# Tokens stage of an attention and mixture-of-experts kernel: gates applied to the silu outputs, the second layer summed in PSUM

**Profiler page.** The page is one execution under the profiler, slowest core; times in us unless marked ns, Lnnn a source line. Parts: engine busy times, 40 slices in busy tenths (PEclk is TensorE's granted clock), DMA queues, the critical chain, the costliest instruction groups (busy, mean ns, idle before and its releaser), DMA issues. The chain is left out here.

```text
span 4294.6 us, 62611 instructions
## 1 busy us (share of the span) xinstructions
PE 3970.0 (92%) x21474; PEld 2638.7 (61%) x21474; DVE 2641.0 (61%) x3663; ACT 2556.8 (60%) x2754; POOL 107.7 (3%) x60
## 2 busy tenths in 40 slices
PE   4998889949999999999999999999999999999956
PEld 3666666626666666666666666666666666666634
DVE  4665556566666666666666666666666666666512
ACT  1333333226767777677677776767767777777720
POOL 0111111100000000000000000000000000000000
PEclk9999999969999999999999999999999999999977
DMA  5333333335454445544444555444554544455437
GB/s 166 118 117 119 109 108 118 113 86 115 104 108 102 100 98 113 111 103 104 102 100 104 113 105 108 102 102 97 110 112 103 106 102 100 99 113 110 88 94 237
DMA packets 258368, 474.57 MB, mean 111 GB/s; under 512 B 67974, under 2 KB 156934, under 8 KB 251910
## 3 DMA queue, kind: packets, MB, share of 16 engines
q1 hardware_dynamic: 249832, 465.07, 46.1%
q10 hardware_dynamic: 8448, 8.39, 0.6%
HBM read 154.95 MB, written 116.00 MB: 63 GB/s over the span
## 5 line engine op out<-in xcount | busy, mean ns | idle before, releaser
L677 ACT ACTIVATE sb_probs<-ps_attention 128x1024 f32<-128x1024 f32 x2048 | 1969.9, 1027 | 933.0 <-PE ps_attention L722 880.2
L722 PE MATMUL ps_attention<-sb_qa,sb_ka 128*128 128x512 f32 x4096 | 1316.0, 402 | 4.4 <-DMA sb_qb<-sb_shift_lo 4.4
L722 PE MATMUL ps_attention<-sb_qb,sb_kb 114*128 114x512 f32 x4096 | 1289.8, 396 | 0.0
L722 PEld LDWEIGHTS ps_attention<-sb_qa,sb_ka 128*128 128x128 f32 x4096 | 756.9, 190 | 375.4 <-issue 217.7
L734 PE MATMUL ps_attention<-sb_probs,sb_v_ones 128*32 128x512 f32 x8192 | 942.5, 595 | 0.0
L722 PEld LDWEIGHTS ps_attention<-sb_qb,sb_kb 114*128 114x128 f32 x4096 | 776.4, 190 | 180.3
L734 PEld LDWEIGHTS ps_attention<-sb_probs,sb_v_ones 128*32 128x32 f32 x8192 | 290.1, 110 | 455.2 <-issue 326.9
L356 PE MATMUL ps_tokens<-sb_w_sb,sb_hid 128*128 128x256 f32 x1152 | 324.1, 402 | 34.7 <-DVE sb_y L483 31.4
L842 DVE COPY sb_q_own<-ps_attention 128x512 f32<-128x512 f32 x128 | 88.5, 691 | 405.3 <-PE ps_attention L746 405.3
L257 ACT ACTIVATE sb_qk_hi<-ps_tokens,sb_bqk_sb 128x512 fp32r<-128x512 f32 x64 | 44.0, 688 | 411.0 <-PE ps_tokens L309 411.0
L356 PEld LDWEIGHTS ps_tokens<-sb_w_sb,sb_hid 128*128 128x128 f32 x1152 | 197.8, 189 | 147.5 <-DVE sb_y L483 127.5
(11 more groups left out here) (119 smaller groups left out, 3575.8 us busy)
## 6 DMA issues: line engine op xcount, KB each, us to landing
sb_ka<-sb_k_high SPq DMA_DIRECT2D x256, 256.0 KB, 4.9
sb_qa<-sb_q_high SPq DMA_DIRECT2D x128, 256.0 KB, 3.5
sb_qa<-sb_q_low SPq DMA_DIRECT2D x128, 256.0 KB, 4.7
sb_qb<-sb_q_high SPq DMA_DIRECT2D x128, 256.0 KB, 5.3
sb_kb<-sb_k_low SPq DMA_DIRECT2D x128, 256.0 KB, 6.0
sb_q_src<-QE SPq DMA_DIRECT2D x128, 128.0 KB, 5.4
sb_k_src<-KE SPq DMA_DIRECT2D x128, 128.0 KB, 2.5
sb_qb<-QS SPq DMA_DIRECT2D x64, 256.0 KB, 3.8
```

The costliest lines, as they stand in the source:

```text
L677: act.activation(probs[:, tb % (2 * GROUP), half * HALF:(half + 1) * HALF], ps_s[:, BUF[k], :], ACT.Exp, scale=0.125).then_inc(exp_done, 1)
L722: mm = pe.matmul(ps_s[:, BUF[k], c * 512:(c + 1) * 512], rows[K][s][0:depth, tb * P:(tb + 1) * P], rows[Q][s][0:depth, at:at + 512], start ...
```

**Old kernel.**

| what | value |
|---|---|
| profiled execution, own time | 4296.33 us |
| its span | 4294.6 us |
| granted TensorE clock, mean | 0.981 |
| PE, busy | 3970.0 us (92%) |
| DVE, busy | 2641.0 us (61%) |
| ACT, busy | 2556.8 us (60%) |
| `ps_tokens<-...` first and last instruction | 55.0 and 861.6 us |
| 70.00 to 140.00 us: PE, DVE, ACT busy | 65.41, 40.56, 31.83 us |
| ScalarE, one silu over 512 columns (L275) | 0.688 us (median) |
| VectorE, one `qk_lo` over 512 columns (L428) | 0.749 us (mean, 200 to 400 us) |

**Computes.**

```python
xn = _layernorm(x)
q, k, v = xn @ Wq.T + bq, xn @ Wk.T + bk, xn @ Wv.T + bv
attn = softmax(0.5 * dot(q, k) / sqrt(16) + 0.5 * helical(q, k))   # 16 heads
a = (attn @ v) @ Wo.T + bo
shared = silu(xn @ sW1 + sb1) @ sW2 + sb2
activation = sqrt(softplus(xn @ routing_W.T + expert_bias))
combine = top-2 of 8 activations, the others 0
hdn = silu(einsum('nd,edh->enh', xn, rW1) + rb1)
y = einsum('enh,ehd->end', hdn, rW2) + rb2
return x + a + shared + einsum('ne,end->nd', combine, y)
```

**Modification.** The gates, transposed, are stored to DRAM and read back broadcast over 128 partitions (`gate_b`, 8 x 512 values). VectorE multiplies each routed expert's silu output with its gates. ScalarE rounds the result (`hid_hi`), VectorE takes the rest (`hid_lo`), and TensorE adds three products for each of nine experts and one product for the biases in one PSUM bank, for 128 tokens at a time. VectorE adds x to it twice a tile. The second layer of tile t runs in tile t + 1, between its q/k projections and its hidden layers. The stores of the pairs are issued behind the gates' broadcast; ScalarE copies the pairs ahead of the silus. q and k take their own PSUM banks in part (`ps_qk`), v is kept for two tiles. `split_weights` also splits w2 and b2. In `attention` one wait and part of a memset go.

```diff
@@ split_weights
+                dve.wait_ge(small_in, 8 * 16)
+                dve.tensor_copy(a["w2_hi"][:, :, :], w2_raw[:, :, :])
+                dve.tensor_copy(b2_rounded[:, :], b2_raw[:, :]).then_inc(hi_done, 1)
+                dve.wait_ge(hi_done, 2)
+                dve.tensor_tensor(a["w2_lo"][:, :, :], w2_raw[:, :, :], a["w2_hi"][:, :, :].bitcast(F32), ALU.subtract)
...
@@ tokens, sync
+                        sp.wait_ge(gate_t_out, t + 1)
+                        sp.dma_start(a["GS"], gate_t[:, :]).then_inc(gate_out, 16)
+                        sp.wait_ge(gate_out, (t + 1) * 16)
+                        for k in range(2):
+                            sp.dma_start(gate_b[:, k * 4:(k + 1) * 4, :],
+                                         a["GS"][k * 4:(k + 1) * 4, :].rearrange("(o e) t -> o e t", o=1).broadcast_to([P, 4, TOK])).then_inc(gate_in[k], 16)
                         for part, (tile, ready) in enumerate(((pairs_hi, pairs_hi_ready), (pairs_lo, pairs_lo_ready))):
...
-                        sp.wait_ge(unit_out, (t + 1) * SUB * UNITS)
...
+                        if not (first and j == 0):
+                            store_y(t - 1)
@@ tokens, scalar
+                        pairs_of(t, pairs_hi, qk_hi, qk_hi_ready, pairs_hi_ready)
+                        pairs_of(t, pairs_lo, qk_lo, qk_lo_ready, pairs_lo_ready)
+                        act.preload_act_table_set(SILU_SET)
+                        if not (first and j == 0):
+                            copy_gate_t(t)
+                        silu(t, j, 0)
+                        round_hid(t, j, 0)
+                        for e in range(1, 5):
+                            silu(t, j, e)
...
                             round_xt(t + 1, j + 1)
...
+                        for e in range(5, NX):
+                            silu(t, j, e)
+                            round_hid(t, j, e - 4)
+                        for e in range(5, NX):
+                            round_hid(t, j, e)
@@ tokens, tensor
+                def second_layer(t, j, s):
+
+                    out = ps_y[:, s // 2, (s % 2) * E:(s % 2 + 1) * E]
+                    if s % 2 == 0:
+                        wait(pe, y_ready, 2 * t - 1 + s // 2)
+                    for e in range(NX):
+                        if s == 0:
+                            pe.wait_ge(hid_hi_ready, t * NX + e + 1)
+                        pe.matmul(out, hid_hi[:, e, s * P:(s + 1) * P], w2_hi[:, e, :], start=(e == 0), stop=False)
+                        pe.matmul(out, hid_hi[:, e, s * P:(s + 1) * P], w2_lo[:, e, :], start=False, stop=False)
+                        if s == 0:
+                            pe.wait_ge(hid_lo_ready, t * NX + e + 1)
+                        pe.matmul(out, hid_lo[:, e, s * P:(s + 1) * P], w2_hi[:, e, :], start=False, stop=False)
+                    if s == 0:
+                        pe.wait_ge(gate_s_ready, t + 1)
+                    mm = pe.matmul(out, gate_s[:, j % 2, s * P:(s + 1) * P], a["b2_split"][:, :], start=False, stop=True)
...
+                        if not start:
+                            for s in range(SUB):
+                                second_layer(t - 1, j - 1, s)
+                                if s == 2:
+                                    turn_gate(t)
...
-                        for s in range(SUB):
-                            for u in range(UNITS):
-                                n = s * UNITS + u
-
-                                wait(pe, unit_out, t * SUB * UNITS + n - 1 if n else t * SUB * UNITS)
-                                for k, e in enumerate(range(2 * u, min(2 * u + 2, NX))):
-                                    pe.wait_ge(silu_done, t * NX + NX)
-                                    out = ps_y[:, n % 2, k * E:(k + 1) * E]
-                                    mm = pe.matmul(out, hid[:, e, s * P:(s + 1) * P], a["w2_sb"][:, e, :], start=True, stop=(e > 0))
...
@@ tokens, vector
+                def take_y(t, slot, k):
...
+                    dve.tensor_tensor(y[:, 2 * k:2 * k + 2, :].rearrange("p s e -> p (s e)"), ps_y[:, k, :],
+                                      x[:, slot, 2 * k:2 * k + 2, :].rearrange("p s e -> p (s e)"), ALU.add).then_inc(y_ready, 1)
+                def split_gate(t, j):
...
+                def weigh_hid(t, j, e):
+                    dve.wait_ge(silu_done, t * NX + e + 1)
+                    dve.wait_ge(gate_in[(e - 1) // 4], (t + 1) * 16)
+                    slot = hid[:, (j * NX + e) % RING, :]
+                    dve.tensor_tensor(slot, slot, gate_b[:, e - 1, :], ALU.mult).then_inc(gated, 1)
+
+                def low_hid(t, j, e):
+                    dve.wait_ge(hid_hi_ready, t * NX + e + 1)
+                    dve.tensor_tensor(hid_lo[:, e, :], hid[:, (j * NX + e) % RING, :], hid_hi[:, e, :].bitcast(F32),
+                                      ALU.subtract).then_inc(hid_lo_ready, 1)
...
-                                        ins = dve.scalar_tensor_tensor(out=out, in0=part, scalar=gate[:, j % 2, s, e - 1:e],
-                                                                       in1=out, op0=ALU.mult, op1=ALU.add)
...
+                        if more:
+                            normalise(t + 1, j + 1, (j + 1) % 4)
+                        if not (first and j == 0):
+                            take_y(t - 1, (j - 1) % 4, 0)
+                        split_gate(t, j)
+                        if not (first and j == 0):
+                            take_y(t - 1, (j - 1) % 4, 1)
+                        low_hid(t, j, 0)
+                        for e in range(1, 4):
+                            weigh_hid(t, j, e)
                         if more:
                             low_xt(t + 1, j + 1)
...
+                        for e in range(4, NX):
+                            weigh_hid(t, j, e)
+                            low_hid(t, j, e - 3)
+                        for e in range(NX - 3, NX):
+                            low_hid(t, j, e)
```

More of the change, by code:

```diff
@@ L133, in tokens @@
         rank = sb("rank", [P, SUB, NE])
[L134 to L137, removed]
+        gate = sb("gate", [P, SUB, 3, NE + 2])
+        gate_t = sb("gate_t", [NE, TOK])
+        gate_r = sb("gate_r", [GB, TOK], F32R)
+        gate_s = sb("gate_s", [GB, 2, TOK], F32R)
+        gate_b = sb("gate_b", [P, NE, TOK])
+        hid = sb("hid", [P, RING, TOK])
+        hid_hi = sb("hid_hi", [P, NX, TOK], F32R)
+        hid_lo = sb("hid_lo", [P, NX, TOK], F32R)
+        y = sb("y", [P, SUB, E])
         ps = ctx.enter_context(nc.psum_tensor("ps_tokens", [P, 8, 512], F32))
-        ps_t, ps_a, ps_v, ps_y = ps[:, 0:2, :], ps[:, 2:4, :], ps[:, 4:6, :], ps[:, 6:8, :]
+        ps_a, ps_t, ps_v, ps_y = ps[:, 0:2, :], ps[:, 2:4, :], ps[:, 4:6, :], ps[:, 6:8, :]
+        ps_qk = [ps[:, bank, :] for bank in (2, 3, 0, 1)]
         x_in = [sem(f"x_in{j}") for j in range(4)]
@@ L151, in tokens @@
             sem("gate_ready"), sem("gate_t_ready"), sem("gate_t_out"))
+        gate_r_ready, gate_s_ready = sem("gate_r_ready"), sem("gate_s_ready")
         ln_step, stats_ready, rank_ready = sem("ln_step"), sem("stats_ready"), sem("rank_ready")
-        qk_out = [sem(f"qk_out{m}") for m in range(4)]
-        pairs_hi_ready, pairs_lo_ready, pairs_out = sem("pairs_hi_ready"), sem("pairs_lo_ready"), sem("pairs_out")
-        v_out, y_out = [sem(f"v_out{j}") for j in range(TILES)], [sem(f"y_out{j}") for j in range(2)]
+        qk_out, pairs_hi_ready, pairs_lo_ready, pairs_out = (
+            sem("qk_out"), sem("pairs_hi_ready"), sem("pairs_lo_ready"), sem("pairs_out"))
+        gate_out, gate_in = sem("gate_out"), [sem("gate_in0"), sem("gate_in1")]
+        v_out, y_out = [sem(f"v_out{j}") for j in range(2)], sem("y_out")
         ROUTER_STEPS = 9
-        UNITS = 5
+        QK_OUT, PAIRS_OUT = 8 * 16, 16 * 16
+        T = B * TILES
         with nc.Block() as block:
@@ L166, in load_x, with store_y, batch @@
                     sp.dma_start(x[:, j], a["x"][bass.ds(t * TOK, TOK), :].rearrange("(s p) e -> p s e", p=P)).then_inc(x_in[j], 16)
+                def store_y(t):
+                    sp.wait_ge(y_ready, 2 * t + 2)
+                    sp.dma_start(a["PART"][bass.ds(t * TOK, TOK), :].rearrange("(s p) e -> p s e", p=P), y[:, :, :]).then_inc(y_out, 16)
                 for j in range(2):
                     load_x(j, j)
-                def batch(b, last):
+                def batch(b, first, last):
                     for j in range(TILES):
@@ L231, in batch @@
                         t = b * TILES + j
-                        if not (last and j == TILES - 1):
-                            rstd_of(t + 1, j + 1)
                         pool.wait_ge(soft_ready, t + 1)
@@ L236, in batch @@
                                            powers[:, 1, :], ALU.pow).then_inc(active_ready, 1)
+                        if not (last and j == TILES - 1):
+                            rstd_of(t + 1, j + 1)
                 batch(0, False)
```

(115 more changed lines are left out.)

172 lines of the change are left out of this document (78 added, 94 removed).

**Forecast.** TensorE's own work and a loop of about 39 us, meeting at several points, were to set 41.5 us a tile: sixteen times 8.7 is 139 us, less 5 and 12, 122 net, 4171, stated as 4175 us (4135 to 4230).

**After the run.** The kernel now needs 3.0% less time.

The kernel after took 4162.39 us (median; 4161.18 to 4166.45), beside 4292.65 us for the kernel before in the same comparison. The ratio is 0.9698, with a 95% interval of 0.9681 to 0.9715: 3.0% faster, 130 us.

A forecast was written before the change was run, and what follows sets the result against it.

The forecast's parts named there:

- VectorE sets the pace of the old second layer: Old second layer, 23.3 us a tile: 32 gated sums of 0.484 us and four additions on VectorE fill some 17 us.
- the 159.4 us "until L483": Old second layer: TensorE said to sit idle for 159.4 us in all, 10 a tile, until source line L483.
- TensorE's new second layer takes about 14 us: New second layer: 108 products of 256 columns and four for biases, about 14 us a tile instead of 23.3.
- VectorE loses about 2 us a tile and ScalarE gains 7, and neither is full: Tokens stage: VectorE loses 17 us and gains about 15; ScalarE gains about 7 to near 25; tile 41 us.
- A tile takes 41.5 us: Tokens stage: 41.5 us a tile instead of 50.2, as TensorE's 37 to 39 us and the loop meet at several points.
- a loop of some 39 us: Each tile: v and logits, router, ranks and gates, transposition, store and broadcast, multiplications, roundings and subtractions, about 39 us.
- Store and broadcast take 7 us: Gates' DRAM round trip in each tile: estimated 7 us from a 256 KB transfer's 6.0 us, with latency twice.
- The way to a slower kernel: Gates' broadcast landing 12 us later than estimated: loop about 53 us a tile, 4355 us in all; slower given 0.05.
- Splitting w2 costs 5 us: Weight splitting: some 5 us given back from the gain.
- The last tile's second layer costs 12 us: End of the tokens stage: the last second layer, now alone behind the loop, gives back 12 us.
- Attention does not change: Attention stage: no change in time expected.

**Why the prediction held, and where steps of it missed.**

The main cause of the 130 us: a tile of the tokens stage fell from 50.2 to 41.3 us, because the second layer, at 14.8 us instead of 23.3, is no longer paced by VectorE's gated sums, and because it runs a tile later, where it covers the copies of the pairs, the router and the broadcast of the gates. The rest of a tile hardly changed (26.9 and 26.5 us). The sum in PSUM without the delay does not bring the gain (4363 us, with ScalarE's order as in the change); the delay without the sum in PSUM was not tried, nor was what came along with the two: the pairs copied ahead of the silus, the PSUM banks of q and k, v kept for two tiles.

- *VectorE sets the pace of the old second layer.* Right. With half the gated sums left out, and every product of TensorE kept, the kernel before took 4221.46 us instead of 4296.67, and its second layer about 19 us instead of 23.3. But the figure given for it was misread: the 159.4 us "until L483" are not TensorE's idle time of 10 us a tile. They are 31.4 us before matmuls, 2 a tile, and 127.5 us before weight loads, which run beside the matmuls. The rest of the gain does not come from the split into rounded and low parts either: with plain float32 products summed in PSUM the kernel took 4165.40 us against 4162.39.
- *TensorE's new second layer takes about 14 us.* It took 14.8: 27 products at 0.119 us and the bias's product for each 128 tokens come to 3.7 us with the change-over. The Trainium skill's page "TensorE: Matmul & The Clock Gate" (Wait — 56ns, not 53.3ns?) gives the distance of two products as the columns over 2.4 GHz plus 2.5 ns, or the columns over 1.2 GHz when the clock is low. For 264 columns that is, as an estimate from the page, 112.5 and 220 ns. The trace agrees at the low clock (0.22 us); at the full clock it has about 122 ns, and the measured distance is the one to reckon with.
- *VectorE loses about 2 us a tile and ScalarE gains 7, and neither is full.* Right in the main: between 100 and 600 us VectorE was busy for 26.1 us a tile where it had been 29.9, and ScalarE for 22.5 where it had been 17.2.
- *A tile takes 41.5 us.* The measured 41.3 is right, but the reason was half right. The prediction had a loop of some 39 us through router, store, broadcast and subtractions, beside TensorE's own 37 to 39, and let the two meet at several points. That step failed: the loop is there, but it did not set the tile. The runs show TensorE's own 38.2 us and one wait: 2.34 us for VectorE, which ends its subtractions and takes `qk_lo` before it takes v, and in 5 of 15 tiles twelve products at half the clock behind it (1.1 us). With v taken ahead of the last three subtractions the kernel took 4119.59 us, a tile of 38.2 us. With one broadcast for all tiles the time stayed (4165.57 us). The loop is not far below, for in the kernel of 4119.59 us TensorE waits for the gates in 6 tiles. So it is the end of VectorE's chain that showed, and not the whole loop.
- *Store and broadcast take 7 us.* The queue issues the broadcast 1.5 us behind the store and a half lands 6.3 us later (median): 7.8 us. It is hidden with little to spare. With the broadcast issued behind the pair stores, some 7 us later, the kernel took 4238 us, and 75 us of the gain were gone. The way to a slower kernel that the prediction named was thus the right one to fear: behind the pair stores it costs 4.5 us a tile (45.8 for 41.3). Its figure does not add up, though: a loop of 39 us that gets 12 us longer is 51 us, not 53, and by the same sum about 4323 us and not 4355. The Trainium skill's page "DMA: Bandwidth & Descriptors" (Rules for kernel authors) advises to issue a transfer early and wait late, so that its fixed cost overlaps work. The two runs agree: 4162 us with the early issue, 4238 us with the late one.
- *Splitting w2 costs 5 us.* This step failed. VectorE's four instructions are busy for 4.65 us (24.06 to 28.6 us), but beside the stores of the helical weights, whose issue alone runs until after 34 us and behind which the queue issues the load of x. The tokens stage began at 44.4 us, not later than before (46.1).
- *The last tile's second layer costs 12 us.* From the last turn of the gates to the last store it is 34.3 us where it was 25.4: about 9.
- *Attention does not change.* From its first weight load to the end of the program it took 3413.1 us where it had taken 3416.1. The cause of these 3 us, a part of which is behind attention, was not tried.

The sum of what was measured: 15 times 8.9 us is 133, 2 more by the earlier start, less 9 for the tail, and 4 outside, 130 in all. The prediction reckoned a gain of 118 us and came out 12 short. It was short by the 5 us for w2, 3 for the tail, 4 that it rounded up by, 2 by which the stage began earlier and 4 outside. It was over by 6, as it took 16 tiles at 8.7 us where 15 times 8.9 counts. So part of the closeness is errors that cancel, and the tile of 41.5 us rested on a loop that did not bind.

What the prediction did not say is that the delay by a tile is indispensable in this order of the work. With the second layer in its own tile and ScalarE's order as in the change, the kernel took 4363 us, 1.6% above the kernel before; about half of what a tile grew by was waiting, and about half the same products at a lower granted clock (0.88 for 0.97).

**What to carry to other kernels.**

When two engines take turns on small pieces through PSUM, move the factor that differs from piece to piece ahead of the matmul, so that PSUM can do the sum; and then look at how long that factor takes to get there, and put other work of the matmul engine in that time. A transfer that leaves the time unchanged when removed may still have no room at all: move it a little later as well before calling it free. Cheaper products are worth nothing while their preparation brings a wait of the same length; here the split was worth nothing as made, and 46 us once VectorE took v earlier and that wait was gone (4119.59 against 4165.40 us with plain float32, which has no such wait).

**What the runs showed of the hardware.**

- After an idle stretch of TensorE of 2.34 us the granted clock was 0.50 (the 1.2 GHz level) in some tiles, with twelve products 0.22 us apart, and 1.00 in others, with the same products 0.12 us apart. Among the kernels with the new second layer the mean clock between 100 and 600 us went roughly with the idle time: 0.99 with TensorE busy for 495 of the 500 us and 1.00 at 493, 0.97 and 0.98 at 468, 0.94 at 441 and 0.88 at 417. The kernel before, whose idle time comes in pieces of at most 1.7 us but for two at the loop's turn, had 1.00 at 448.
- A 1024 KB read from DRAM broadcast over 128 partitions landed in 6.3 us (median, 4.2 to 8.4). The attention stage's 256 KB transfers from one SBUF buffer to another took 3.5 to 6.0 us (medians).
- A float32 product of 256 columns takes two records 0.22 to 0.23 us apart, 0.45 us in all; three products of rounded and low parts take 0.36 us.
